# Reordering one batch of a cross-attention on Trainium2: last tile's scores, row-max matmuls, sum of marks

### What does this kernel compute?

```python
# x: 16 x 64 x 128, context: 16 x 1601 x 128, mask: 16 x 64 x 1601, 16 heads of 8
q = heads(layernorm(x) @ Wq + bq)
k, v = heads(context @ Wk + bk), heads(context @ Wv + bv)
scores = einsum('bhqd,bhkd->bhqk', q, k) / sqrt(8)
scores = where(mask > 0, scores, -10000.0)
x = x + einsum('bhqk,bhkd->bhqd', softmax(scores), v) @ Wo + bo
x = x + self_attention(layernorm(x))
x = x + experts(layernorm(x))
```

### Which lines change?

The 13th tile's scores stand before the last V step of the batch and no longer after it, and `wide_uses` follows. The products of tile 10 move into their own batch. `FILL_PLAN` has four places in each of six rounds: after the even tile's scores, after the products, after the odd tile's scores, after the step. `max_rows` comes after the products of tiles 8 and 9; `copy_max` comes after `key_lo` of the second half; the sum of marks (`mark_sum`) is taken at the end of a batch, for two batches ahead, in front of the copy of the values.

```diff
--- before.py
+++ after.py
@@ -61,7 +61,7 @@
 
 
 FILLS = 26
-FILL_PLAN = [(3, 2, 1), (2, 2, 2), (2, 1, 1), (2, 2, 2), (2, 2, 0), (0, 0, 0)]
+FILL_PLAN = [(2, 2, 0, 2), (1, 2, 0, 3), (2, 1, 0, 1), (2, 0, 0, 3), (2, 1, 2, 0), (0, 0, 0, 0)]
 
 
 STEPS = [(1, "V", 1), (2, "T", 0), (2, "K", 0), (2, "T", 1), (2, "K", 1), (2, "V", 0)]
@@ -85,10 +85,11 @@
     for b in range(B):
         for i in range(6):
             uses += [("tile", b, 2 * i), ("tile", b, 2 * i + 1)]
+            if i == 5:
+                uses.append(("tile", b, NT - 1))
             ahead, kind, half = STEPS[i]
             if b + ahead < B:
                 uses.append((kind, b + ahead, half))
-        uses.append(("tile", b, NT - 1))
     return {use: n for n, use in enumerate(uses)}
 
 
@@ -453,10 +454,13 @@
                 for i in range(6):
                     exp(b, 2 * i)
                     exp(b, 2 * i + 1)
+                    if i == 2 and b == 0:
+                        mark_sum(1)
+                    if i == 5:
+                        exp(b, NT - 1)
+                        if b + 2 < B:
+                            mark_sum(b + 2)
                     step(b, i)
-                    if i == 0 and b + 1 < B:
-                        mark_sum(b + 1)
-                exp(b, NT - 1)
 
 
         @block.tensor
@@ -642,24 +646,25 @@
                             fill(b + 1, next(fills))
 
                 for i in range(6):
-                    first, second, third = FILL_PLAN[i]
+                    first, second, third, fourth = FILL_PLAN[i]
                     scores(b, 2 * i, masked)
                     next_fills(first)
-                    if i == 5 and b + 1 < B:
-                        max_rows(b + 1)
                     if i == 0 and b > 0:
-                        pv(b - 1, NT - 3)
                         pv(b - 1, NT - 2)
                         pv(b - 1, NT - 1)
                     if i > 0:
                         pv(b, 2 * i - 2)
                         pv(b, 2 * i - 1)
+                    if i == 5 and b + 1 < B:
+                        max_rows(b + 1)
                     next_fills(second)
                     scores(b, 2 * i + 1, masked)
+                    next_fills(third)
+                    if i == 5:
+                        scores(b, NT - 1, masked)
+                        pv(b, NT - 3)
                     step(b, i)
-                    next_fills(third)
-                scores(b, NT - 1, masked)
-            pv(B - 1, NT - 3)
+                    next_fills(fourth)
             pv(B - 1, NT - 2)
             pv(B - 1, NT - 1)
 
@@ -806,19 +811,19 @@
                             unit(b + 1, next(fills))
 
                 for i in range(6):
-                    first, second, third = FILL_PLAN[i]
+                    first, second, third, fourth = FILL_PLAN[i]
                     next_units(first)
                     if i == 0 and b > 0:
                         copy_outs(b - 1)
-                    next_units(second)
-                    next_units(third)
+                    next_units(second + third + fourth)
                     if i == 2 and b + 2 < B:
                         key_lo(b + 2, 0)
                     if i == 4 and b + 1 < B:
                         find_max(b + 1)
-                        copy_max(b + 1)
                     if i == 4 and b + 2 < B:
                         key_lo(b + 2, 1)
+                    if i == 4 and b + 1 < B:
+                        copy_max(b + 1)
             copy_outs(B - 1)
 
 
```

### What did one profiled run look like?

The page is one execution under the profiler, slowest core; times in us unless marked ns, Lnnn a source line. Parts: engine busy times, 40 slices in busy tenths (PEclk is TensorE's granted clock), DMA queues, the critical chain, the costliest instruction groups (busy, mean ns, idle before and its releaser), DMA issues. The chain is left out here.

```text
span 747.6 us, 17151 instructions
## 1 busy us (share of the span) xinstructions
PE 656.9 (88%) x6557; PEld 506.8 (68%) x6557; DVE 418.3 (56%) x1500; ACT 397.3 (53%) x534; POOL 228.9 (31%) x202
## 2 busy tenths in 40 slices
PE   4686989989898998989989898998997876999997
PEld 2355776767667666676767667676775464798987
DVE  3685757557575665757557575665806466321112
ACT  2241665656566575655656566565662474625340
POOL 6351333343433335333333533343007023111110
PEclk9795999999999999999999999999998898999999
DMA  7653546545564654546545565534142000001011
GB/s 177 142 127 77 133 113 163 135 99 130 125 149 123 138 137 106 142 115 158 143 98 134 118 151 130 133 94 107 30 129 62 1 1 14 1 29 57 28 42 29
DMA packets 61484, 75.22 MB, mean 101 GB/s; under 512 B 9808, under 2 KB 45896, under 8 KB 61384
## 3 DMA queue, kind: packets, MB, share of 16 engines
q1 hardware_dynamic: 59896, 73.27, 40.7%
q10 hardware_dynamic: 1488, 0.53, 0.3%
HBM read 33.59 MB, written 0.52 MB: 46 GB/s over the span
## 5 line engine op out<-in xcount | busy, mean ns | idle before, releaser
L730 DVE CUSTOM_DVE_ANT_0 masked_scores_junk<-scores_rows,mark_pass 128x512 bf16<-128x512 f32 (+1 forms) x512 | 268.2, 572 | 156.6 <-PE scores_rows L533 155.9
L406 ACT ACTIVATE probs<-wide 128x1024 f32<-128x1024 f32 (+1 forms) x208 | 211.4, 1021 | 177.3 <-PE wide L549 152.7
L549 PE MATMUL wide<-q_pass,key_stack 98*128 98x256 f32 (+1 forms) x832 | 146.0, 299 | 37.4 <-ACT values L392 13.9
L533 PE MATMUL scores_rows<-key_stack,q_pass 96*128 96x512 f32 (+1 forms) x512 | 165.1, 409 | 9.2 <-DVE chunk_max L730 8.6
L549 PEld LDWEIGHTS wide<-q_pass,key_stack 98*128 98x128 f32 (+1 forms) x832 | 116.6, 187 | 74.4 <-issue 69.3
L322 POOL TENSOR_SCALAR mark_pass<-mask_raw 128x1601 bf16<-128x1601 int32 x16 | 89.9, 5618 | 193.7 <-DMA mask_raw<-in_mask_BxSxS_if 193.7
L313 POOL TENSOR_TENSOR q_pass<-q_roles,constants 96x256 fp32r<-96x256 f32 x124 | 71.9, 608 | 137.1 <-PE wide L549 124.6
L582 PE MATMUL out_acc<-probs,values 128*32 128x128 f32 (+1 forms) x3328 | 113.3, 277 | 0.3 <-ACT probs L406 0.3
L533 PEld LDWEIGHTS scores_rows<-key_stack,q_pass 96*128 96x128 f32 x512 | 79.7, 193 | 38.9 <-DVE chunk_max L730 19.4
L582 PEld LDWEIGHTS out_acc<-probs,values 128*32 128x32 f32 (+1 forms) x3328 | 85.7, 110 | 29.6 <-issue 26.4
L1369 ACT ACTIVATE hidden<-moe_bank,b_cols 128x512 f32<-128x512 f32 x64 | 41.3, 689 | 49.8 <-PE moe_bank L1405 48.6
(11 more groups left out here) (168 smaller groups left out, 590.6 us busy)
## 6 DMA issues: line engine op xcount, KB each, us to landing
key_stack<-keys_hi SPq DMA_DIRECT2D x128, 128.0 KB, 2.4
mask_raw<-in_mask_BxSxS_if SPq DMA_DIRECT2D x32, 400.2 KB, 6.5
key_stack<-keys_hi SPq DMA_DIRECT2D x128, 72.1 KB, 2.1
context<-in_ctx SPq DMA_DIRECT2D x16, 512.0 KB, 4.8
key_stack<-keys_lo SPq DMA_DIRECT2D x64, 128.0 KB, 2.4
key_stack<-keys_lo SPq DMA_DIRECT2D x64, 72.1 KB, 2.1
context<-in_ctx SPq DMA_DIRECT2D x16, 256.0 KB
w<-in_L_ffn_w SPq DMA_DIRECT2D x16, 256.0 KB, 3.0
```

What stands on the lines that cost most here:

```text
L406: nc.scalar.activation(probs[0:r, n % 3, :], bank(use)[0:r, :], ACT.Exp).then_inc(read_of(use), 1)
L533: last = nc.tensor.matmul(s1[n % 3][:, w * i:w * i + w], q1[b % 2][0:KS, P * j:P * j + P], kst[b % 2][0:KS, j // 2, 512 * c:512 * c + w], ...
L549: last = nc.tensor.matmul(s2[0:r, 256 * g:256 * g + 256], kst[b % 2][p0:p1, g, P * t:P * t + r], q2[b % 2][p0:p1, 256 * g:256 * g + 256], ...
L730: op = nc.vector.tensor_tensor_reduce(out=sjunk[:, n % 3, at:at + w], in0=s1[n % 3][:, at:at + w], in1=a1[b % 2][:, 512 * c:512 * c + w], ...
```

### How long did it take before?

| what | value |
|---|---|
| time, median of 3 (lowest to highest) | 752.06 us (751.78 to 752.41) |
| the profiled execution: time, span | 749.38 us, 747.6 us |
| busy: PE, DVE, ACT, POOL | 88%, 56%, 53%, 31% |
| from 299 to 331 us (about one batch): PE, DVE, ACT busy | 29.25, 20.42, 19.59 us of 32.00, clock 1.00 |
| values products (L582), 208 tiles | 113.3 us |
| sum of marks (L410), one of them at 333.17 us | 1.54 us |
| scores of a tile (L549), from its start to the next instruction group | 0.5 to 0.6 us |

### Did it help?

Run time went down by 3.4%.

The changed kernel took 727.32 us (723.96 to 729.10) against 752.23 us for the kernel before beside it: a ratio of 0.9662, 95% interval 0.962 to 0.9705, 24.9 us less.

What follows compares the result with a forecast made beforehand. TensorE was taken to set the pace, so only its 40.4 us of waits could be gained: 40 less 4 for the maxima's tie less 7 for moved waits is 29 us, giving 723 us, range 715 to 737.

Steps and rivals of the forecast that it cites:

- The last tile in front of the values step: At the batch's end: next batch's first scores wait for the last exp, not the late values copy; 1.00 us a batch.
- I take all 40.4 us as removable: TensorE's cross-attention waits: values copy 13.9 us, exp 10.3, chunk maxima 8.6, low keys 7.6; all removable, less what is left over.
- 7 us for waits that only move: In the cross-attention: 7 us taken off the gain for TensorE waits that only move.
- the row-max matmuls leave VectorE's key pass: Mid-batch: row-max products behind the step keep two from VectorE's key pass and put work between an exp and its scores.
- The maxima's way to the next batch as a tie, 4 us: At the batch's end: TensorE's work of about 3.5 us against the maxima's 3.3; 0.3 us in each of 14 batches.
- the 2.9 us that were used: Time from VectorE's last copy of the maxima (322.33) to the end of its second transfer (about 325.3).
- The strongest way to the other side: Maxima ready too late, transfer exposed 3 us each batch: all 40 us eaten, about 755 us; slower overall given 0.04.
- The sum of marks as harmless: ScalarE's 1.5 us sum delays the values copy, but the scores needing that bank have some 3 us of products before them.
- The clock: In the cross-attention: TensorE busy about 29 of every 32 us at full clock.

### Why was the prediction nearly right?

The forecast was 723 us with 715 to 737; the measured time was 727.3 us, 24.9 us less than before where 29 were forecast. The mechanism was right: TensorE sets the pace, the change removes none of its work, and the gain is its short waits. The cause of the gain, outright: TensorE's waits in the cross-attention fell from 48.7 us to 25.9 us (21.3 by the matmuls' rows and 4.6 by the weight loads'), and its last transpose of the maxima came 23.6 us earlier.

**The last tile in front of the values step.** It was said that the next batch's first scores would then wait for the last exp and not for the late values copy. Right: that wait, 13.9 us in all, vanished, in the whole change and with this part alone. The prediction left out that the values step now takes the bank of tile 11 and waits for its exp, 0.33 us in each of 14 batches, 4.6 us. With this part alone the kernel took 739.4 us against 748.5 us, and its waits fell by 13.9 us and rose by 4.7 us there.

**"I take all 40.4 us as removable", less 7 us for waits that only move.** This is the step that was mis-sized. The waits that moved were 9.3 us for the low keys and those 4.6 us for the exp: 13.9 us and not 7. Of the 8.6 us for VectorE's chunk maxima 1.6 us were not removable by the order, as they stayed in every kernel tried, and 1.3 us of short gaps at issue came. The whole sum by the traces is 40.4 - 13.9 - 1.6 - 1.3, less 1.3 for the transfers (next paragraph), plus 0.5 that the transpose's waits fell: 22.8 us. The prediction had the row-max matmuls leave VectorE's key pass so that no wait would remain there. In fact the chain from the keys' matmul over ScalarE's high keys, VectorE's low keys (1.28 us for this half) and the scores of tile 7 is longer than the work that is left on TensorE beside it. The old plan hid it behind a row-max matmul that itself waited 0.5 us for the chunk maxima; the new one shows it as 0.6 us for the low keys. Moving one row-max matmul of 0.5 us back in front of tile 7 took this wait from 9.3 to 0.9 us and brought 5.3 us of exp waits and 3.0 us of short gaps at issue instead, with the same 30.36 us a batch. One matmul covered one of the two places and opened the other. That the chain itself would have to be shortened is a reading; it was not tried.

**The maxima's way to the next batch as a tie, 4 us.** Right in kind, but three times too high: the wait for the transfers rose by 1.3 us, from 4.4 to 5.7 us. Besides the first batch it shows in two batches (0.66 and 0.32 us) and in the last one (1.48 us for 1.15 us before); in all others the scores start without it. In such a batch TensorE needed 4.1 us from the transpose to the first scores (278.79 to 282.92 us) against some 3.6 us for the maxima, so half a microsecond was spare. One reading under it was wrong: the two intervals of 0.67 us that the prediction took for the transfers, ending at 325.3 us, are their issue on SyncE, and the first of them began 1.2 us after VectorE's last copy. The way is seen in the first batch, where TensorE has nothing else: from the end of VectorE's last copy at 66.12 us to the scores at 68.99 us, 2.87 us. That this is the 2.9 us that were used is luck. The Trainium skill, page "SBUF — State Buffer", section "The DMA setup-cost knee", says that a transfer pays a roughly fixed 2 us, whatever its size, most of it for completion; the trace agrees in kind, with 2.87 us for two transfers of 4 KB.

**The strongest way to the other side, the transfers exposed by 3 us in each batch.** It did not come about in any kernel, but single batches came near: with the maxima's order alone one wait of 2.23 us and a batch of 34.49 us instead of 31.7, and with tile and sum both put back one of 1.54 us and a batch of 34.58 us instead of 31.1.

**The sum of marks as harmless.** Right, but by a condition that the prediction did not see as one. With the sum put back the kernel took 728.6 us, a ratio of 0.9707 that can't be told from 0.9662. In the changed kernel the delayed copy ended at 314.58 us, and the scores that need its bank started at 316.71 us. With the sum left in front of the values copy and the tile put behind the values step, the kernel took 765.8 us, more than the 748.9 us of the kernel before beside it. There the first scores of a batch wait for that copy, 1.64 us, and in six of eleven batches the clock fell to its lower level behind it. With both put back it took 738.8 us.

**The clock.** The prediction took the clock as full throughout the cross-attention, and nothing as changed behind it. In the last batch that did not hold, neither before nor after: behind the first scores' wait of 1.15 us the granted clock was 0.54 for 3 us before, and behind 1.48 us it was 0.50 and 0.55 for 7 us after. From the last transpose on the profiled execution lost 3.3 us against the one before. This is no more than the ten kernels differ by there (204.2 to 209.5 us), so it is not shown to be an effect of the change.

Not seen in the prediction at all is that the parts don't add. Alone, tile, row-max plan and maxima's order gave 0.60, 0.26 and 0.09 us a batch, together 0.95 us, against 1.52 us for the three together and 1.77 us for the whole change with the sum of marks. A part of this is that the order alone lost in two batches what it gave in the others; with the median batch in place of the mean the three give 0.55, 0.21 and 0.30 us alone, 1.06 us, against 1.62 us together. The plan ends its row-max matmuls later, and needs the transpose of the maxima behind the two values products to hide that: without the new maxima's order the transpose waits 0.34 us and tile 11 waits 0.51 us for the low keys in each batch. Taking this order back out of the changed kernel cost 0.66 us a batch (733.95 us for 727.32 us), though alone it gave nothing that can be measured in the time.

### What carries over to other kernels?

When waits on two rotating buffers are to be removed by reordering, list for each move which use becomes the neighbour two places on, and what now stands in front of its reader on the other engine: the gain of a move and the harm of another (here 1.5 us of side work in front of a copy) depend on it. Ask of each wait whether filler work covers the chain or only changes the name of the wait, and price those that move by the chain's length. Test the parts out of the whole as well as alone, since a part that alone gives nothing may carry the others.

### What did the runs show of the hardware?

- A single wait on an otherwise busy TensorE can cost twice. Behind waits of 1.54, 1.64 and 2.23 us the granted clock was about 0.5 for some 3 to 7 us (half is the 1.2 GHz level, 1.0 the 2.4 GHz level), and a batch took 33.1 to 34.8 us instead of 31.1 to 31.7. The length of the wait alone doesn't decide it: behind 1.52 us the clock stayed at 1.00, and behind the wait of 1.64 us, the same in every batch of one kernel, it fell in six of eleven batches. Behind waits of 1.00 us, 14 times in the kernel before, it stayed; behind one of 1.15 us, in that kernel's last batch, it fell. The Trainium skill, page "TensorE: Matmul & The Clock Gate", section "Loop structure matters more than you think", warns of waits between matmuls after which the array runs cold; the traces agree in part, as the clock fell behind some waits of 1.15 to 2.23 us and stayed behind others.
- The maxima's transfers were slower in single batches. Beyond the first and last batch their wait is seen in one or two batches of seven of the ten kernels, in four of these at the ninth interval between transposes, which is 31.15 us in the changed kernel where its neighbours are 30.17 and 30.24. In it the two issues on SyncE started 1.0 us apart instead of 0.7, and 4.25 us passed from VectorE's last copy (309.74 us) to the scores (313.99 us), against 2.87 us in the first batch. What lengthened them was not tried.
